# Two input slabs transposed by TensorE ahead of four chained expert layers

## The chip, the core and the metric

The kernel runs on one core of a Trainium2 chip. The metric is the device time of one execution in microseconds. Before the change it is 1421.62 us (median of three runs, 1421.21 to 1421.64).

## The reference, cut to what matters

Four layers are chained on x of shape (2, 8, 512, 256) in float32. Each one normalises x in groups of two slabs, applies an expert MLP with its own weights for each of 8 experts, and adds the result to x:

```python
def _gn(v, G=4, eps=1e-05):          # groups of 2 of the 8 channels, over 2 x 512 x 256 values
    g = v.reshape(B_, G, C_ // G, H_, W_)
    m = jnp.mean(g, axis=(2, 3, 4), keepdims=True)
    s = jnp.var(g, axis=(2, 3, 4), keepdims=True)
    return ((g - m) / jnp.sqrt(s + eps)).reshape(v.shape)
...
h = jnp.einsum('ebnd,edh->ebnh', xe, w1) + b1[:, None, None, :]     # 256 -> 1024
h = jax.nn.gelu(h)
out = jnp.einsum('ebnh,ehd->ebnd', h, w2) + b2[:, None, None, :]    # 1024 -> 256
...
x = x + _L0_conv_ref(_gn(x), ...)    # then L1, L2 (no biases, exact GELU) and L3
```

A slab is one (batch, channel) pair: 512 tokens of 256 values, 512 KB. There are 16.

## The kernel before, in words

All 16 slabs stay in SBUF with the features on the partitions: feature 2p + c of token t is at partition p, column c * 512 + t (`resid`, and `x0` for slabs 0 to 7). Matrix products in full precision are made of three products of rounded parts: a value is split into a high part (rounded to fp32r) and a low part (value minus high part), and each product is hi*hi + hi*lo + lo*hi. ACT rounds the weights (`round_half`, L482) and makes the high part of the hidden values (`gelu`, L476; L477 makes the unrounded GELU); POOL subtracts to make the low parts of the weights (`lo_part`, L269) and normalises the input (`normalise`, L276 to L283); DVE makes the low part of the hidden values (`low_hidden`, L590), adds the results to the residual (`add_out`) and takes statistics (`statistics`, L527 and L529).

The work is a list of tiles (g, j, k): g is one of 32 (layer, expert) pairs, j one of its two slabs, k one of 8 blocks of 128 hidden units. `hidden(n)` makes 6 matmuls of 512 columns into `hid_ps` (2 halves c of the contraction, 3 products each, L382 to L384), `second(n)` 6 into `out_ps` (L400 to L402). TensorE's order is hidden(0), hidden(1), hidden(2), then second(n - 3) and hidden(n) in turn. Semaphores hold the order between engines; each engine runs its own list, written out by hand.

Before the first tile stands a start-up that every engine has its part in:

- SP issues loads in the order: slabs 0 and 1 (`load_pair(0)`, four DMAs a slab, L196), the first halves of w1 and w2 (L186, L190), slabs 8 and 9 (`load_pair(4)`), the second halves, then group 1. A slab goes to `blocks` in pieces of 256 bytes, so that DVE's transposes of 32x32 blocks put the features on the partitions.
- DVE takes the statistics of slab 0, transposes it (`turn_x`, L546), takes those of slab 1, makes the deviations from the group's mean (L644 to L649), transposes slab 1, makes the variance (L654), copies the biases out of PSUM (L657, L658), and then normalises slab 0 in two halves of 512 columns for the first tiles (L663 to L667: value, high part, low part), each with a signal `xn_first`. Then come the statistics of slabs 8 and 9 and the first `low_hidden`.
- TensorE runs 22 warm-up products on the identity (each fp32, so two passes: 44 instructions, L429), the sums over partitions for mean (L435) and variance (L440), the transposes of the biases (L445, L447), 11 more fillers (L451, 22 passes), and then tile 0. Tile 0 waits for `w1_ready`, and for `xn_first` 1 ahead of its half c = 0 and 2 ahead of c = 1.
- POOL makes the low part of the first half of w1, then the power that gives 1/sd (`x_deviation`, L326); after `xn_first` 2 the low parts of w2 and of the second halves follow.

Of the kernel before, what the change touches and what calls it, by code (L numbers as in the profile page):

```python
# [31 lines left out]
WARM_UP = 11  # L32
# [31 lines left out]
def conv_layers(nc, x, w1s, b1s, w2s, b2s, out):  # L64

    x_v = x.rearrange("b e (t r) (q d) -> (b e) q r t d", r=B, q=Q)
    out_v = out.rearrange("b e (t r) (q d) -> (b e) q r t d", r=B, q=Q)
    w1_v = [w.rearrange("e (p c) f -> e p c f", c=C) for w in w1s]
# [3 lines left out]
    with ctx:  # L72
# [51 lines left out]
        bias_ps = out_ps[:, J - 1, C - 1, :]  # L124
# [9 lines left out]
        x_taken = sem("x_taken")  # L134
        means_spread = sem("means_spread")
# [7 lines left out]
        w2_rounded = sem("w2_rounded")  # L143
        w1_ready = sem("w1_ready")
# [36 lines left out]
        def _(sp):  # L181
            def load_half(g, h):
                layer, e = divmod(g, E)
                if g > 0:
                    sp.wait_ge(w1_ready, 2 * g - 1 + h)
                sp.dma_start(w1_raw[:, :, h * HALF * P:(h + 1) * HALF * P],  # L186
                             w1_v[layer][e, :, :, h * HALF * P:(h + 1) * HALF * P]).then_inc(w1_loaded[h], 16)
                if g > 0:
                    sp.wait_ge(w2_ready, 2 * g - 1 + h)
                sp.dma_start(w2_raw[:, h * HALF:(h + 1) * HALF, :],  # L190
                             w2_v[layer][e, :, h * HALF:(h + 1) * HALF, :]).then_inc(w2_loaded[h], 16)

            def load_slab(pair, i):
# [25 lines left out]
            load_half(1, 1)  # L219
            sp.wait_ge(x_taken, 4)  # L220
            load_pair(5)
            sp.wait_ge(x_taken, 6)
            load_pair(2)
            load_half(2, 0)
            sp.wait_ge(x_taken, 8)
# [5 lines left out]
            sp.wait_ge(x_taken, 10)  # L231
# [24 lines left out]
        def _(pool):  # L256
# [72 lines left out]
            lo_part(0, 0, w1_half, w1_rounded, w1_ready)  # L329
# [6 lines left out]
            pool.wait_ge(x_taken, 3)  # L336
            normalise(0, 1)
            for g in range(G - 1):
# [11 lines left out]
                if g == 0:  # L350
                    pool.wait_ge(x_taken, 4)
                if g == 1:
                    x_deviation(2)
                    pool.wait_ge(x_taken, 8)
                if g == 3:
                    x_deviation(3)
                    pool.wait_ge(x_taken, S)
# [9 lines left out]
        def _(pe):  # L367
            def hidden(n):
# [4 lines left out]
                if k % HALF == 0 and j == 0:  # L373
                    pe.wait_ge(w1_ready, 2 * g + k // HALF + 1)
# [32 lines left out]

            def spread_means(job):
# [3 lines left out]
                pe.wait_ge(x_stats, X_JOB_STATS[job])  # L412
                o = small_ps[:, at:at + n].rearrange("p (h s) -> p h s", h=h1 - h0)
# [28 lines left out]
            mm.then_inc(vars_spread, 1)  # L442
            pe.wait_ge(bias_loaded, 16 * 4)
# [6 lines left out]
            for _ in range(WARM_UP):  # L450
                nc.tensor.matmul(hid_ps[:, 0, 0:P], ident, ident, start=True, stop=True)  # L451
# [13 lines left out]
        def _(act):  # L465
# [17 lines left out]

            for i, b in enumerate(b1s):
# [6 lines left out]
            nc.scalar.activation(act_first[:, :], minus_half[:, 0, 0:1], GELUS[0])  # L491
            round_half(0, 0, w1_half, w1_loaded, w1_rounded)
            round_half(0, 0, w2_half, w2_loaded, w2_rounded)
            act.wait_ge(bias_ready, 1)
# [28 lines left out]
        def _(dve):  # L523
# [7 lines left out]
            def x_statistics(m):  # L531
# [3 lines left out]
                place, count = stage_of[pair]  # L535
                dve.wait_ge(x_loaded[place][i], 16 * Q * count)
                half = T // C
                statistics([stages[place][:, i, c * half:(c + 1) * half, :] for c in range(C)],
                           x_mv[:, slab // E, slab % E, :], x_stats)
# [99 lines left out]
            turn_x(0)  # L639
# [15 lines left out]
            n1, n2 = 2 * E * K, 2 * E * C  # L655
            dve.wait_ge(bias_turned, 1)
            nc.vector.tensor_copy(b1_cols[:, :], bias_ps[:, 0:n1])  # L657
            nc.vector.tensor_copy(b2_cols[:, :], bias_ps[:, n1:n1 + n2]).then_inc(bias_ready, 1)  # L658

            dve.wait_ge(x_norms, 1)  # L660
            halves = [slice(c * N, (c + 1) * N) for c in range(C)]
            for toks in halves:
# [5 lines left out]
                                        ALU.subtract).then_inc(xn_first, 1)  # L668
            x_statistics(2)
# [82 lines left out]
```

## Time and profile before

| | |
|---|---|
| median of 3 runs | 1421.62 us |
| the profiled execution | 1423.76 us |
| its span, first to last instruction | 1421.9 us |
| mean granted TensorE clock | 0.997 of full |
| busy: TensorE, DVE, ACT, POOL | 1411.2, 588.6, 732.8, 629.9 us |

The rows that follow come from the profiled execution, whose own time is 2.1 us above the median of the runs. In a row of the timeline, the first number is the start from the beginning of the span and the second the time from the start to the end of the group; in square brackets stands the idle time of the engine before it and what ended that. Matmuls are pipelined, so a duration on PE can reach into that of the next.

### The profile page before, as it was taken

Reading aid. Unit: us, or ns where it says so; the run is one execution under the profiler, and the core shown is the slowest. Engines: PE = TensorE matmul, PEld = TensorE weight load, DVE = VectorE, ACT = ScalarE, POOL = GpSimd, SP = SyncE. Lnnn points to the kernel's source line nnn. Section 1 sums busy time; section 2 is a strip of 40 time slices with the busy share of each in tenths; the row PEclk is TensorE's granted clock in tenths of the full one; section 3 lists DMA queues with packets and bytes.
Section 4 is the critical chain, followed back from the end, with each engine's and each line's share of the span. In section 5 each row is a group of like instructions: output and inputs, shape, how many; then the busy total and the mean of one; then the engine's idle time right before and its main releaser. Section 6 shows DMA issues by size and latency. Waiting matters only on the chain.

```text
span 1421.9 us, 16186 instructions
## 1 busy us (share of the span) xinstructions
PE 1411.2 (99%) x6329; PEld 1173.0 (82%) x6329; DVE 588.6 (41%) x956; ACT 732.8 (52%) x1172; POOL 629.9 (44%) x401
## 2 busy tenths in 40 slices
PE   8999999999999999999999999999999999999998
PEld 7888888888888888888888888888888888888888
DVE  5766543344443344432444423444334444234443
ACT  3555555555554454554544544545545555555554
POOL 4455443443724554254542545425543473354420
PEclk9999999999999999999999999999999999999999
DMA  9551111102111021111112112111120331232311
GB/s 216 106 126 45 45 60 35 56 30 59 60 58 31 30 74 45 59 31 58 47 43 60 51 39 60 44 46 59 30 59 30 89 89 42 77 89 66 84 30 30
DMA packets 119117, 85.03 MB, mean 60 GB/s; under 512 B 69744, under 2 KB 102656, under 8 KB 119040
## 3 DMA queue, kind: packets, MB, share of 16 engines
q1 hardware_dynamic: 118304, 83.77, 21.7%
q8 instruction: 50, 0.82, 0.2%
q10 hardware_dynamic: 736, 0.21, 0.1%
q14 instruction: 27, 0.22, 0.1%
HBM read 75.58 MB, written 8.39 MB: 59 GB/s over the span
## 4 chain that ended last, share of the span: by engine, by line
PE 98%; DMA 0%; SPq 0%; DVE 0%; POOL 0%; issue 0%; ACT 0%; DVEq 0%; POOLq 0%
PE hid_ps L382 16%; PE hid_ps L383 16%; PE hid_ps L384 16%; PE out_ps L400 16%; PE out_ps L402 16%; PE out_ps L401 16%; DMA w_raw<-w 0%; SPq L196 0%; POOL w_lo L269 0%; ACT w_hi L482 0%; DVE blocks L627 0%; DVE xn_lo L667 0%; POOL rstd L326 0%; DVE resid L663 0%; DVE resid L603 0%
## 5 line engine op out<-in xcount | busy, mean ns | idle before, releaser
L590 DVE TENSOR_TENSOR h_lo<-hid_ps,h_hi 128x512 fp32r<-128x512 f32 (+1 forms) x520 | 355.1, 683 | 802.9 <-ACT hid_ps L477 802.6
L269 POOL TENSOR_TENSOR w_lo<-w_raw,w_hi 128x1024 fp32r<-128x1024 f32 x128 | 310.0, 2426 | 536.8 <-ACT w_hi L482 533.2
L382 PE MATMUL hid_ps<-xn_hi,w_hi 128*128 128x512 f32 (+1 forms) x1040 | 402.9, 387 | 2.5 <-DVE xn_lo L667 2.4
L383 PE MATMUL hid_ps<-xn_lo,w_hi 128*128 128x512 f32 (+1 forms) x1040 | 402.4, 387 | 0.0
L384 PE MATMUL hid_ps<-xn_hi,w_lo 128*128 128x512 f32 (+1 forms) x1040 | 402.2, 387 | 0.0
L400 PE MATMUL out_ps<-h_hi,w_hi 128*128 128x512 f32 (+1 forms) x1040 | 401.6, 386 | 0.0
L401 PE MATMUL out_ps<-h_lo,w_hi 128*128 128x512 f32 (+1 forms) x1040 | 401.2, 386 | 0.0
L402 PE MATMUL out_ps<-h_hi,w_lo 128*128 128x512 f32 (+1 forms) x1040 | 401.2, 386 | 0.0
L476 ACT ACTIVATE h_hi<-hid_ps,b_cols 128x512 fp32r<-128x512 f32 (+1 forms) x264 | 178.8, 677 | 319.7 <-PE hid_ps L384 319.7
L476 ACT ACTIVATE h_hi<-hid_ps 128x512 fp32r<-128x512 f32 x256 | 153.2, 599 | 351.8 <-PE hid_ps L384 351.8
L382 PEld LDWEIGHTS hid_ps<-xn_hi,w_hi 128*128 128x128 f32 x1040 | 196.0, 188 | 42.8 <-issue 2.6
L384 PEld LDWEIGHTS hid_ps<-xn_hi,w_lo 128*128 128x128 f32 x1040 | 196.0, 188 | 39.6
L383 PEld LDWEIGHTS hid_ps<-xn_lo,w_hi 128*128 128x128 f32 x1040 | 196.0, 188 | 39.3
L402 PEld LDWEIGHTS out_ps<-h_hi,w_lo 128*128 128x128 f32 x1040 | 195.4, 188 | 39.2
L401 PEld LDWEIGHTS out_ps<-h_lo,w_hi 128*128 128x128 f32 x1040 | 195.4, 188 | 39.2
L400 PEld LDWEIGHTS out_ps<-h_hi,w_hi 128*128 128x128 f32 x1040 | 195.3, 188 | 39.3
L477 ACT ACTIVATE hid_ps<-hid_ps,b_cols 128x512 f32<-128x512 f32 (+1 forms) x264 | 169.1, 640 | 0.0
L283 POOL TENSOR_TENSOR xn_lo<-x_cur,xn_hi 128x1024 fp32r<-128x1024 f32 x63 | 151.8, 2409 | 9.6 <-issue 0.4
L477 ACT ACTIVATE hid_ps<-hid_ps 128x512 f32<-128x512 f32 x256 | 151.9, 593 | 0.0
L482 ACT ACTIVATE w_hi<-w_raw 128x1024 fp32r<-128x1024 f32 x128 | 140.0, 1094 | 8.3 <-DMA w_raw<-w 8.3
L276 POOL TENSOR_SCALAR x_cur<-resid,neg_mean,rstd 128x1024 f32<-128x1024 f32 x56 | 67.4, 1204 | 11.4 <-issue 10.7
L527 DVE BATCH_NORM_STATS2 bn<-resid 128x6 f32<-128x512 f32 x108 | 69.5, 686 | 5.3 <-issue 0.4
(69 smaller groups left out, 307.1 us busy)
## 6 DMA issues: line engine op xcount, KB each, us to landing
w_raw<-w SPq DMA_DIRECT2D x128, 512.0 KB, 4.0
out<-blocks SPq DMA_DIRECT2D x60, 128.0 KB, 2.5
blocks<-x SPq DMA_DIRECT2D x32, 128.0 KB, 3.5
resid<-x SPq DMA_DIRECT2D x24, 128.0 KB, 4.6
x<-x SPq DMA_DIRECT2D x8, 128.0 KB, 4.7
out<-blocks SPq DMA_DIRECT2D x6, 64.0 KB, 2.1
out<-blocks ACTq DMA_DIRECT2D x2, 64.0 KB, 2.2
resid<-b ACTq DMA_DIRECT2D x2, 32.0 KB
```

The source lines that it names most:

```text
L269: nc.gpsimd.tensor_tensor(lo, raw, hi.bitcast(F32), ALU.subtract).then_inc(ready, 1)
L283: nc.gpsimd.tensor_tensor(xn_lo[:, g % 2, j, :], x_cur[:, :], xn_hi[:, g % 2, j, :].bitcast(F32), ALU.subtract).then_inc(xn_ready, 1)
L382: nc.tensor.matmul(o, w1_hi[:, c, cols], hi, start=(c == 0), stop=False)
L383: nc.tensor.matmul(o, w1_hi[:, c, cols], lo, start=False, stop=False)
L384: mm = nc.tensor.matmul(o, w1_lo[:, c, cols], hi, start=False, stop=(c == C - 1))
L400: nc.tensor.matmul(o, w2_hi[:, k, c, :], hi, start=(k == 0), stop=False)
L401: nc.tensor.matmul(o, w2_hi[:, k, c, :], lo, start=False, stop=False)
L402: mm = nc.tensor.matmul(o, w2_lo[:, k, c, :], hi, start=False, stop=(k == K - 1))
L476: nc.scalar.activation(h_hi[:, n % LAG, 0:t1 - t0], o, GELUS[layer], bias=bias)
L477: nc.scalar.activation(o, o, GELUS[layer], bias=bias).then_inc(gelu_done, 1)
L482: nc.scalar.activation(hi, raw, ACT.Copy).then_inc(rounded, 1)
L590: nc.vector.tensor_tensor(h_lo[:, n % LAG, 0:t1 - t0], hid_ps[:, n % LAG, 0:t1 - t0], h_hi[:, n % LAG, 0:t1 - t0].bitcast(F32), ALU.subtra ...
```

## The change

Slabs 0 and 1 are loaded as they lie in memory: partition p holds tokens 4p to 4p + 3 with all their 256 features, 4 KB in one piece, one DMA a slab. TensorE transposes them in blocks of 128x128 (eight a slab) into `out_ps`, and ACT copies the result to `x0`. The statistics of these slabs read the rows. TensorE runs 8 warm-up products, and fillers in places between. The transposes of the biases come after those of slab 1 and write to `small_ps`; ACT copies them out. The low part of the first half of w1 is made by DVE in two pieces, one for each half of the contraction, with a signal `w1_first`: the first ahead of the normalisation of slab 0, the second behind it. The load of the second half of w1 comes ahead of slabs 8 and 9. Counts and stage numbers in the waits follow.

```diff
-WARM_UP = 11
+WARM_UP = 8
+FILL = 6
+    x_r = x.rearrange("b e (p a) d -> (b e) p a d", p=P)
-        bias_ps = out_ps[:, J - 1, C - 1, :]
+        bias_ps = small_ps[:, 0:256]
...
+        x_rows = blocks[:, :, :, :].rearrange("p j t w -> p j (t w)").rearrange("p j (a d) -> p j a d", d=D)
-        stage_of = [(0, 1), (0, 2), (0, 3), (0, 4), (1, 1), (1, 2), (1, 3), (2, 1)]
+        stage_of = [None, (0, 1), (0, 2), (0, 3), (1, 1), (1, 2), (1, 3), (2, 1)]
...
+            def load_rows(i):
+                sp.dma_start(x_rows[:, i, :, :], x_r[i, :, :, :]).then_inc(x_loaded[0][i], 16)
-            load_pair(0)
+            load_rows(0)
+            load_rows(1)
             load_half(0, 0)
+            load_w1(0, 1)
             load_pair(4)
-            load_half(0, 1)
+            load_w2(0, 1)
             load_half(1, 0)               # its w1 part now waits for w1_first, 2
-            sp.wait_ge(x_taken, 2)
+            sp.wait_ge(x_stats, 2)
+            sp.wait_ge(rows_turned, 2)
             load_pair(1)
...
-            lo_part(0, 0, w1_half, w1_rounded, w1_ready)          # POOL
             x_deviation(0).then_inc(x_norms, 1)
             pool.wait_ge(xn_first, 2)
             lo_part(0, 0, w2_half, w2_rounded, w2_ready)
...
                     if n == 0:                                    # TensorE, hidden(n)
                         pe.wait_ge(xn_first, c + 1)
+                        pe.wait_ge(w1_first, c + 1)
...
+            def turn_rows(i):
+                for c in range(C):
+                    for a in range(N // P):
+                        tr = nc.tensor.transpose(out_ps[:, i, c, a:N:N // P], x_rows[:, i, a, c:D:C], ident)
+                tr.then_inc(rows_turned, 1)
...
-            for _ in range(2 * WARM_UP):
-                nc.tensor.matmul(small_ps[:, 0:P], ident, ident, start=True, stop=True)
+            keep_warm(WARM_UP)             # so many products ident x ident into hid_ps
+            pe.wait_ge(x_loaded[0][0], 16)
+            turn_rows(0)
+            keep_warm(2)
+            pe.wait_ge(x_stats, 2)
             for i in range(2):
-                if i == 0:
-                    pe.wait_ge(x_stats, 1)
-                else:
-                    pe.wait_ge(x_stats, 2)
                 mm = nc.tensor.matmul(small_ps[:, 256:257], spread[:, :], x_mv[:, 0, i, 0:1], ...)
             mm.then_inc(means_spread, 1)
+            keep_warm(2)
             pe.wait_ge(devs_made, 1)
...
             mm.then_inc(vars_spread, 1)
+            pe.wait_ge(x_loaded[0][1], 16)
+            turn_rows(1)
+            pe.wait_ge(x_vars, 1)
             pe.wait_ge(bias_loaded, 16 * 4)
...
-            for _ in range(WARM_UP):
-                nc.tensor.matmul(hid_ps[:, 0, 0:P], ident, ident, start=True, stop=True)
+            keep_warm(FILL)
...
+            def keep_rows(i):                                     # ACT
+                act.wait_ge(rows_turned, i + 1)
+                for c in range(C):
+                    op = nc.scalar.activation(x0[:, i, c * N:(c + 1) * N], out_ps[:, i, c, :], ACT.Copy)
+                op.then_inc(rows_kept, 1)
...
+            keep_rows(0)
             round_half(0, 0, w1_half, w1_loaded, w1_rounded)
+            keep_rows(1)
             round_half(0, 0, w2_half, w2_loaded, w2_rounded)
+            act.wait_ge(bias_turned, 1)
+            nc.scalar.activation(b1_cols[:, :], bias_ps[:, 0:n1], ACT.Copy)
+            nc.scalar.activation(b2_cols[:, :], bias_ps[:, n1:n1 + n2], ACT.Copy).then_inc(bias_ready, 1)
...
             x_statistics(0)                                       # DVE
-            turn_x(0)
             x_statistics(1)
...
-            turn_x(1)
             dve.wait_ge(vars_spread, 1)
             nc.vector.tensor_scalar(v, small_ps[:, 272:273], -1.0, EPS, ALU.mult, ALU.add).then_inc(x_vars, 1)
-            dve.wait_ge(bias_turned, 1)
-            nc.vector.tensor_copy(b1_cols[:, :], bias_ps[:, 0:n1])
-            nc.vector.tensor_copy(b2_cols[:, :], bias_ps[:, n1:n1 + n2]).then_inc(bias_ready, 1)
+            def first_low(c):
+                raw, hi, lo = w1_half(0)
+                return nc.vector.tensor_tensor(lo[:, c, :], raw[:, c, :], hi[:, c, :].bitcast(F32),
+                                               ALU.subtract).then_inc(w1_first, 1)
+            dve.wait_ge(w1_rounded, 1)
+            first_low(0)
+            dve.wait_ge(rows_kept, 1)
             dve.wait_ge(x_norms, 1)
             for toks in halves:
                 ...                        # normalise, round, subtract, signal xn_first
+            first_low(1)
             x_statistics(2)
             x_statistics(3)
```

## Rows read from the trace of the kernel before

**Rows 1.** The page: span, and part 4, the chain's shares by engine.

```profile
span 1421.9 us, 16186 instructions
...
PE 98%; DMA 0%; SPq 0%; DVE 0%; POOL 0%; issue 0%; ACT 0%; DVEq 0%; POOLq 0%
```

**Rows 2.** The chain in order of time: start us, us, engine or transfer and line.

```profile
0.72 0.38 SPq L196
...
4.92 6.95 DMA w_raw<-w
11.90 1.07 ACT w_hi L482
13.11 2.01 POOL w_lo L269
...
15.44 0.59 POOL rstd L326
16.06 0.55 DVE resid L663
...
18.02 0.77 PE hid_ps L382
...
23.43 0.43 PE hid_ps L384
...
24.92 0.23 PE hid_ps L382
```

**Rows 3.** The timeline, 0 to 26 us: start, us, engine, line, instructions.

```profile
6.06 1.29 DVE L527 BATCH_NORM_STATS2 bn<-blocks 128x6 f32<-128x512 f32 x2 [6.06 <-DMA blocks<-x]
7.42 0.21 DVE L529 BATCH_NORM_AGGREGATE x_mv<-bn 128x2 f32<-128x12 f32 x1
...
10.93 0.23 DVE L644 TENSOR_SCALAR x_dev<-x_mv,small_ps 128x2 f32<-128x2 f32 x1 [0.48 <-PE small_ps L435]
...
11.67 1.29 DVE L546 STREAM_TRANSPOSE x<-blocks 128x512 f32<-128x512 f32 x2
...
11.81 0.61 PE L440 MATMUL small_ps<-x_dev,spread 128*128 128x1 f32 x4 [0.92 <-DVE x_dev L649]
...
12.89 0.12 DVE L654 TENSOR_SCALAR x_var<-small_ps 128x1 f32<-128x1 f32 x1
...
18.90 0.69 DVE L667 TENSOR_TENSOR xn_lo<-resid,xn_hi 128x512 fp32r<-128x512 f32 x1
...
19.67 2.42 POOL L269 TENSOR_TENSOR w_lo<-w_raw,w_hi 128x1024 fp32r<-128x1024 f32 x1 [3.65 <-DVE xn_lo L667]
...
21.40 0.69 ACT L476 ACTIVATE h_hi<-hid_ps,b_cols 128x512 fp32r<-128x512 f32 x1 [6.33 <-PE hid_ps L384]
...
22.83 0.64 DVE L590 TENSOR_TENSOR h_lo<-hid_ps,h_hi 128x512 fp32r<-128x512 f32 x1
...
25.59 0.48 PE L400 MATMUL out_ps<-h_hi,w_hi 128*128 128x512 f32 x1
```

**Rows 4.** The timeline of TensorE ahead of tile 0.

```profile
12.28 0.31 PE L445 MATMUL out_ps<-resid 128*128 128x128 f32 x1
...
12.85 2.72 PE L451 MATMUL hid_ps<-resid 128*128 128x128 f32 x22
```

**Rows 5.** Windows: stretch, length, busy time (instructions) by engine, granted clock, DMA share, GB/s.

```profile
2.00:8.00 6.00, 5.99 (x30) 6.00 (x31) 1.87 (x4) 1.49 (x2) 0.00 (x0) 1.00 1.08 210
8.00:12.00 4.00, 2.45 (x22) 2.28 (x21) 3.28 (x10) 0.10 (x1) 0.00 (x0) 1.00 1.07 286
...
17.50:18.00 0.50, 0.00 (x0) 0.01 (x1) 0.50 (x2) 0.00 (x0) 0.00 (x0) 0.70 1.44 306
...
24.50:25.00 0.50, 0.50 (x4) 0.40 (x3) 0.00 (x0) 0.50 (x2) 0.50 (x1) 0.97 1.02 362
```

**Rows 6.** The timeline of POOL and of DVE, 45 to 49 us.

```profile
45.28 2.41 POOL L283 TENSOR_TENSOR xn_lo<-x_cur,xn_hi 128x1024 fp32r<-128x1024 f32 x1
...
46.12 2.12 DVE L552 COPY resid<-x 128x1024 f32<-128x1024 f32 x1
```

More of the change, by code:

```diff
@@ L134, in conv_layers @@
         x_taken = sem("x_taken")
+        rows_turned = sem("rows_turned")
+        rows_kept = sem("rows_kept")
         means_spread = sem("means_spread")
@@ L143, in conv_layers @@
         w2_rounded = sem("w2_rounded")
+        w1_first = sem("w1_first")
         w1_ready = sem("w1_ready")
@@ L181, in _, with load_w1, load_w2 @@
         def _(sp):
-            def load_half(g, h):
+            def load_w1(g, h):
                 layer, e = divmod(g, E)
-                if g > 0:
-                    sp.wait_ge(w1_ready, 2 * g - 1 + h)
+                if g == 1 and h == 0:
+                    sp.wait_ge(w1_first, C)
+                elif g > 0:
+                    sp.wait_ge(w1_ready, 2 * g - 2 + h)
                 sp.dma_start(w1_raw[:, :, h * HALF * P:(h + 1) * HALF * P],
                              w1_v[layer][e, :, :, h * HALF * P:(h + 1) * HALF * P]).then_inc(w1_loaded[h], 16)
+            def load_w2(g, h):
+                layer, e = divmod(g, E)
                 if g > 0:
@@ L191, in load_half @@
                              w2_v[layer][e, :, h * HALF:(h + 1) * HALF, :]).then_inc(w2_loaded[h], 16)
+            def load_half(g, h):
+                load_w1(g, h)
+                load_w2(g, h)
             def load_slab(pair, i):
@@ L230, in _ @@
             load_pair(7)
-            sp.wait_ge(x_taken, 10)
+            sp.wait_ge(x_taken, 8)
             load_pair(3)
@@ L335, in _ @@
             x_deviation(1)
-            pool.wait_ge(x_taken, 3)
+            pool.wait_ge(x_taken, 1)
             normalise(0, 1)
@@ L350, in _ @@
                 if g == 0:
-                    pool.wait_ge(x_taken, 4)
+                    pool.wait_ge(rows_kept, 2)
+                    pool.wait_ge(x_taken, 2)
                 if g == 1:
                     x_deviation(2)
-                    pool.wait_ge(x_taken, 8)
+                    pool.wait_ge(x_taken, 6)
                 if g == 3:
                     x_deviation(3)
-                    pool.wait_ge(x_taken, S)
+                    pool.wait_ge(x_taken, S - 2)
                 normalise(g + 1, 0)
@@ L372, in hidden @@
                     pe.wait_ge(xn_ready, J * g + j)
-                if k % HALF == 0 and j == 0:
-                    pe.wait_ge(w1_ready, 2 * g + k // HALF + 1)
+                if k % HALF == 0 and j == 0 and n > 0:
+                    pe.wait_ge(w1_ready, 2 * g + k // HALF)
                 cols = slice(k * P, (k + 1) * P)
@@ L412, in spread_means @@
                 pe.wait_ge(x_stats, X_JOB_STATS[job])
+                pe.wait_ge(bias_ready, 1)
                 o = small_ps[:, at:at + n].rearrange("p (h s) -> p h s", h=h1 - h0)
@@ L427, in _, with keep_warm @@
             pe.wait_ge(ident_set, 2)
-            for _ in range(2 * WARM_UP):
-                nc.tensor.matmul(small_ps[:, 0:P], ident, ident, start=True, stop=True)
+            def keep_warm(times):
+                for _ in range(times):
+                    nc.tensor.matmul(hid_ps[:, 0, 0:P], ident, ident, start=True, stop=True)
+            keep_warm(WARM_UP)
[3 more added lines that the diff above has]
+            pe.wait_ge(x_stats, 2)
             for i in range(2):
-                if i == 0:
-                    pe.wait_ge(x_stats, 1)
-                else:
-                    pe.wait_ge(x_stats, 2)
                 mm = nc.tensor.matmul(small_ps[:, 256:257], spread[:, :], x_mv[:, 0, i, 0:1], start=(i == 0),
@@ L534, in x_statistics @@
                 slab = 2 * pair + i
[L535 to L539, printed above, removed]
+                if pair == 0:
+                    dve.wait_ge(x_loaded[0][i], 16)
+                    held = x_rows[:, i, :, :]
+                    half = D // P
+                    chunks = [held[:, c * half:(c + 1) * half, :] for c in range(C)]
+                else:
+                    place, count = stage_of[pair]
+                    dve.wait_ge(x_loaded[place][i], ROWS_IN[place] + 16 * Q * count)
+                    half = T // C
+                    chunks = [stages[place][:, i, c * half:(c + 1) * half, :] for c in range(C)]
+                statistics(chunks, x_mv[:, slab // E, slab % E, :], x_stats)
             def turn_x(m):
```

9 lines of the change are left out of this document (5 added, 4 removed).

## The prediction, made before the changed kernel ran

> **What bounds the kernel now.** I read four views in this order. The page first: of a span of 1421.9 us nearly the whole of the chain that ended last is TensorE [rows 1]. A chain of matmuls back to back can only shrink if it starts earlier or if its matmuls run at the higher clock, and all edits of this change sit ahead of the first 25 us, so everything is decided there. Then the chain in order of time [rows 2]: it reaches the first real matmul (hidden, tile 0) at 18.02 us, by way of eight x loads issued at half a microsecond each (0.72 to 4.92), the first half of w1 (6.95 us from issue to use, at 11.87), its rounding on ACT, its low part on POOL (13.11 to 15.12), the power for 1/sd behind that on POOL (15.44) and the normalisation of the first half slab on DVE (16.06 on). Third, the timeline [rows 3]: the variance was ready at 13.01, so POOL's low part, not the statistics, held the power back by 2.4 us. Fourth, the windows [rows 5]: TensorE stood still from 15.57 (end of its fillers, 12.85 + 2.72, [rows 4]) to 18.02; the granted clock was 0.70 in 17.5 to 18.0 and 0.97 in 24.5 to 25.0, between these it is the lower level (1.2 GHz), and a matmul of 512 columns took 0.43 us there against 0.23 after [rows 2].
>
> A fixed point for the sum: the first matmul into out_ps starts at 25.59 [rows 3]. Ahead of it stand, in both kernels, three hidden tiles of six matmuls. From there on the order of work is unchanged and matmuls follow one another, so the gain is the distance by which this point moves.
>
> **The change part by part.**
>
> *Loads.* Ahead of w1 stand two issues of x in place of eight. Eight took 4.2 us [rows 2]; two take about 1.1, so w1 is issued near 1.8 in place of 4.92. Data began to move at 2.0 us. While x came in pieces of 256 bytes the core moved 210 GB/s (2 to 8 us), while weights came in pieces of 1 and 2 KB 286 (8 to 12) [rows 5]. Pieces of 4 KB don't occur; I take 286, the nearest, with 210 and the best short window, 362, as ends. Slab 0 was used at 6.06 [rows 3], when 0.85 MB had moved, 0.25 MB more than itself and the biases (0.60). With that lead slab 0 lands at 5.0 and slab 1 (1.13 + 0.25 MB) at 2.0 + 4.8 = 6.8 us (5.8 to 8.6). w1 makes it 1.65 MB, with a lead of 0.25 or of the 0.7 that it had at 11.87: 8.6 to 10.2; I take 9.5. The second half of w1 now goes ahead of pair 4: 2.7 MB at 286, then pair 4's 1.05 MB and the lead at 210, which lands slab 8 at 15.1 and slab 9 at 17.6.
>
> *Statistics to variance.* DVE's transposes of slabs 0 and 1 (1.29 us for one slab) go. From the landing of slab 1: statistics 1.57 (as 6.06 to 7.63); both mean products now wait for both slabs, four passes as in the variance product, 0.61 plus 0.10 of handing over; deviations to the start of the variance product 0.88 (10.93 to 11.81); that product 0.65; variance 0.12, no longer behind a transpose (it came at 12.89, the product had ended at 12.42) [rows 3]. Sum 3.93: variance at 10.75.
>
> *Power and first low part.* POOL is free now, so the power (0.59, [rows 2]) can start at once, beside DVE's new low part of w1, 128x512 from two SBUF operands: 0.69, from the same operation on xn [rows 3]. In parallel, normalisation starts 0.8 us after the variance; one after the other, 1.4. The trace has a pair that excluded each other: a DVE copy begun at 46.12 took 2.12 us and ended 0.55 us after POOL's subtraction of 45.28 to 47.69 [rows 6]. That is nearer to "one after the other"; I take 1.35, so normalisation starts at T = 12.1 (was 16.06). w1 is rounded at 9.5 + 1.1 = 10.6; at its late end the power goes first and the low part second, and T is the same.
>
> The Trainium skill (SBUF — State Buffer, "SBUF: two separate sides") says the same of such a pair: a DVE operation with two SBUF inputs and a GpSimd operation that reads SBUF hold one lock, each for its whole instruction. By it the step is the 1.4; without it T would come 0.55 earlier.
>
> *Second low part.* xn's two halves are ready at T + 1.9 and T + 3.53 (16.06 to 18.0 and 19.59). The low part for the second half of the contraction stands behind both on DVE: 0.75 more, so the fourth matmul may start at 16.4 (was T + 3.6, 19.65). The first three can go at 14.05, and TensorE idles between.
>
> *TensorE ahead of it.* 22 warm-up products become 8. Sixteen transposes come in, eight per slab, unpriced in this shape; nearest rows: one 128x128 transpose, 0.31 by itself, and one pass of the fillers, 2.72 / 22 = 0.124 [rows 4]. I take 0.2. The first eight end about 7.1, and ACT's copies out of PSUM (two at 0.69, [rows 3]) at 8.5, before w1 lands. The second eight stand behind the variance product: 10.65 + 1.6 = 12.25; biases 0.57 (12.28 to 12.85); six fillers, twelve passes, 1.5 at the higher clock or 2.8 at the lower (times 0.43 / 0.23). So the first three real matmuls start between 14.3 and 15.6 and end between 15.0 and 16.9: at worst 0.5 us of this stands on the path, and transposes at 0.31 add 0.9.
>
> *Bias copies* go from DVE to ACT, behind the second rounding; ACT has nothing else until the first GELU, after 17, and the copies end about 15.5. Without that cover they would cost 0.5.
>
> *DVE behind the second low part.* Statistics of slabs 8 and 9 (19.59 to 22.83, 3.24 us) and the first low hidden part (0.64) [rows 3]: 16.3 + 3.24 + 0.64 = 20.2, out_ps at 20.3. Before, TensorE at the lower clock hid these; now they are the next thing late. Slab 9 is wanted at 17.9 and estimated for 17.6.
>
> *TensorE itself:* from 16.4, fifteen matmuls at 0.23 and the product of means: 3.45 + 0.35, 20.2. Each that runs at the lower clock adds 0.2, at most 3.0.
>
> *Sum.* DVE and TensorE both give 20.2 to 20.3; with half of the 0.5 for fillers, 20.5. Gain 25.59 - 20.5 = 5.1 us. The profiled execution took 1423.76 (span 1421.9 and 1.9 around it), so 1418.7 for it; the median of the runs, 1421.62, is 2.1 lower, and 1421.6 - 5.1 = **1416.5**. POOL's next low parts and the normalisation of slab 8 shift with the rest.
>
> **The rivals.**
>
> *Clock.* Between 5.4 and 12.8 us TensorE has little but transposes and one-column products. After 18.02 it took 6.5 us of work until the clock rose (24.5, [rows 2, 5]). If it is low when the fillers start at 12.8 and takes as long, it rises at 19.3: fillers to 15.6, first three to 16.9, 5.6 matmuls at 0.43 to 19.3, 9.4 at 0.23 to 21.5, and 0.35: 21.8, gain 3.8, **1417.8**. With all eighteen low: 23.7, 1419.7. For it: the fall at about 17.7, 2.1 us after the fillers stopped. Against it: 8 to 12 us held only 2.45 us of TensorE work, and the clock stayed at 1.00 [rows 5]. The Trainium skill (TensorE: Matmul & The Clock Gate, "Part 4: PE-mode transpose") holds that transposes don't count as a busy TensorE; no row here shows that, and by it this rival would be the likeliest.
>
> *Loads late.* At 210 GB/s throughout, slab 1 lands at 8.6 and T is 13.9; slab 9, 4.0 MB from 2.0 on, lands at 21, its statistics (1.6) end at 22.7 and out_ps starts at 23.4: gain 2.2, **1419.4**. For it: the rate of the x pieces before. Against it: 286 as soon as the pieces were larger.
>
> *POOL takes the lock first (the other side).* When xn's second half is done, POOL starts its low part of w2 (19.67, 0.08 us after xn_lo's end, 2.42 long, [rows 3]), and DVE's second low part is due there too. If POOL starts first and the two exclude each other as in [rows 6], DVE waits 2.4 us: the fourth matmul starts at 18.9, TensorE has stood for up to 3.9 us, longer than the 2.45 after which it ran at the lower clock, and fifteen matmuls at 0.43 and 0.35 give 25.7: **1421.7**, 0.1 slower. It decides as soon as DVE's instruction starts after POOL's. Against it: DVE's has no wait ahead of it, POOL's has a semaphore.
>
> *It does nothing:* the end is set elsewhere, 1421.6. Against it, the chain.
>
> **How the numbers follow.** Forecast 0.63 (own range 1415.0 to 1418.0: slab 1 at 5.8 and no lock give out_ps at 18.9, gain 6.7; transposes at 0.31 and TensorE low through fillers and first three give 21.9). Clock 0.17, loads 0.10, lock 0.07, nothing 0.03. A measurement here can tell about 0.2%, 2.8 us, so 1418.8. Faster: the forecast, most of the clock case, a third of the loads: 0.81. Same: the rest of these and nearly all of the last two, 0.16. Slower 0.03. The range, 1415.0 to 1419.2, leaves out the lock, "nothing" and the far ends of loads and clock.
>
> **What would show it.** w1 rounded at 10.6; the variance at 10.8; power and first low part one behind the other; normalisation at 12.1; the fourth matmul at 16.4; matmuls there at 0.23 or 0.43, with the granted clock of 15 to 20 us; out_ps at 20.5, held by DVE's low hidden part. I am wrong if out_ps starts after 22.8, or if a new wait of TensorE appears behind it.

## The result, and the profile after

The changed kernel takes 1418.95 us (median of 18 executions, 1418.30 to 1421.36) against 1421.57 (18 executions, 1420.87 to 1422.84): ratio 0.9983 (95% interval [0.9976, 0.9990]), 2.6 us faster. The forecast was 1416.5, so the direction and the range held and the size did not: about half of the 5.1 us that the sum promised came in the median. The profiled execution took 1418.86, with a span of 1417.0.

The page of the changed kernel (span, then the shares of the chain that ended last), to set beside [rows 1]:

```profile
span 1417.0 us, 16161 instructions
...
PE 98%; SPq 1%; DVE 0%; DMA 0%; DVEq 0%; issue 0%
```

The chain in order of time (start, us, engine or transfer, line), which answers to [rows 2]:

```profile
13.62 3.96 DMA resid<-x
...
20.18 1.31 DVE x_dev L627
...
22.08 0.38 PE small_ps L459 x2
...
22.81 0.23 PE hid_ps L410
```

POOL's low part, the power and the wait for the first half of w1 are gone from it. What ends last now is the landing of slab 9, its statistics on DVE (17.67 in the timeline below), and then a one-column DVE operation of 1.31 us, x_dev (the deviations of slabs 8 and 9 from their group's mean), of which the forecast knows nothing. Matmuls follow one another at 0.23, in tile 0 too; in [rows 2] it was 0.43 until 24.5 us.

The timeline of the changed kernel over the same stretch as [rows 3] (start, us, engine, line, instructions, in brackets the idle time before and who ended it):

```profile
4.72 1.29 DVE L582 BATCH_NORM_STATS2 bn<-blocks 128x6 f32<-128x512 f32 x2 [4.72 <-DMA blocks<-x]
...
9.12 1.06 ACT L525 ACTIVATE w_hi<-w_raw 128x1024 fp32r<-128x1024 f32 x1 [0.73 <-DMA w_raw<-w]
...
10.17 0.16 DVE L713 TENSOR_SCALAR x_var<-small_ps 128x1 f32<-128x1 f32 x1 [0.70 <-PE small_ps L480]
10.24 0.68 DVE L718 TENSOR_TENSOR w_lo<-w_raw,w_hi 128x512 fp32r<-128x512 f32 x1
10.48 0.88 POOL L352 TENSOR_TENSOR rstd<-x_var,minus_half 128x1 f32<-128x1 f32 x1 [8.56 <-DVE x_var L713]
...
11.48 0.55 DVE L727 TENSOR_SCALAR resid<-x,neg_mean,rstd 128x512 f32<-128x512 f32 x1 [0.55 <-POOL rstd L352]
...
14.93 0.68 DVE L718 TENSOR_TENSOR w_lo<-w_raw,w_hi 128x512 fp32r<-128x512 f32 x1
15.09 2.82 POOL L295 TENSOR_TENSOR w_lo<-w_raw,w_hi 128x1024 fp32r<-128x1024 f32 x1 [3.73 <-DVE xn_lo L731]
...
15.76 0.47 PE L409 MATMUL hid_ps<-xn_hi,w_hi 128*128 128x512 f32 x1 [1.44 <-DVE w_lo L718]
...
17.67 1.29 DVE L582 BATCH_NORM_STATS2 bn<-resid 128x6 f32<-128x512 f32 x2 [0.40 <-DMA resid<-x]
...
19.09 2.39 POOL L295 TENSOR_TENSOR w_lo<-w_raw,w_hi 128x1024 fp32r<-128x1024 f32 x1 [1.18 <-ACT w_hi L525]
19.16 0.64 DVE L651 TENSOR_TENSOR h_lo<-hid_ps,h_hi 128x512 fp32r<-128x512 f32 x1
...
19.94 0.47 PE L427 MATMUL out_ps<-h_hi,w_hi 128*128 128x512 f32 x1 [0.26 <-DVE h_lo L651]
...
20.18 1.38 DVE L627 TENSOR_TENSOR x_dev<-x_mv,neg_mean 128x1 f32<-128x1 f32 x2
...
22.33 0.48 PE L409 MATMUL hid_ps<-xn_hi,w_hi 128*128 128x512 f32 x1
```

Normalisation starts at 11.48 (16.06 before), the fourth matmul at 15.76, the first into out_ps at 19.94 (25.59 before, [rows 3]), held 0.26 us by DVE's low hidden part as foretold. Behind it x_dev starts 1.09 us after POOL's low part and ends 0.08 after it: two operations on one column that took 1.38 us. TensorE waits 0.52 us for what follows from it (start at 22.08), and the fourth hidden tile begins at 22.33.

The windows (length, busy time by engine, granted clock, DMA share, GB/s) show 312 GB/s where [rows 5] had 210, with x in rows of 4 KB and more of the weights already within these six microseconds, and the higher clock over tile 0:

```profile
2.00:8.00 6.00, 5.71 (x28) 5.52 (x29) 2.99 (x6) 2.18 (x4) 0.00 (x0) 1.00 0.89 312
...
16.00:19.00 3.00, 3.00 (x14) 2.45 (x14) 2.49 (x5) 2.21 (x4) 1.91 (x1) 1.00 0.91 283
```

### The profile page after: what moved, and what is told of

Its sections match the earlier page's. It is cut to its first block, busy times and chain, and to the rows that moved or that the text cites. A ratio compares the mean times of both kernels' runs of the same rounds, so it can differ in the third digit from the quotient of the medians.

```text
span 1417.0 us, 16161 instructions
## 1 busy us (share of the span) xinstructions
PE 1407.2 (99%) x6315; PEld 1169.2 (83%) x6315; DVE 588.9 (42%) x952; ACT 734.8 (52%) x1178; POOL 627.5 (44%) x400
## 4 chain that ended last, share of the span: by engine, by line
PE 98%; SPq 1%; DVE 0%; DMA 0%; DVEq 0%; issue 0%
PE out_ps L427 16%; PE out_ps L429 16%; PE out_ps L428 16%; PE hid_ps L409 16%; PE hid_ps L411 16%; PE hid_ps L410 16%; SPq L214 1%; DMA resid<-x 0%; DVE x_dev L627 0%; SPq L197 0%; DVE blocks L688 0%; SPq L219 0%; DVE bn L582 0%; PE small_ps L459 0%; DVEq L583 0%
```

## The experiments

In the runs below the median stands first, the lowest and highest execution in round brackets, and the ratio to before on the same chip with its 95% interval in square ones. One oddity came first: the profiled execution of before took 1423.76, longer than each of its 18 timed executions. Against that execution the change gained 4.9 (span 1421.9 to 1417.0), against the median 2.6. Theory A, as tested below: the lower clock that [rows 2, 5] show on tile 0 belongs to that one execution; usually it falls where it costs less, so the gain against the median never held those 2 us. Its rival R: the usual execution of before pays for the lower clock too, and the changed kernel loses its gain later.

**The kernel before, profiled a second time** (no edit).

> The kernel before, unchanged, to see its executions one by one. Theory A (the profiled execution of before was not like its usual ones): the stretch at the lower clock from 17.7 to 24.5 us is missing or shorter in most executions, which then end near a span of 1419.7 us (1421.6 as time), and this new profile, if it is such a one, has out_ps start near 23.6 us, held by DVE's first low hidden part (ends 23.47 in the old profile) in place of 25.59. Rival R (the profile costs 2.1 us, and the clock falls in every execution): the clock falls again at about 17.7 us, out_ps starts at 25.6 and the span is 1421.9 us.

Measured: 1421.29 (1420.70 to 1422.25), span 1419.9. Its timeline:

```profile
10.98 1.06 ACT L482 ACTIVATE w_hi<-w_raw 128x1024 fp32r<-128x1024 f32 x1 [6.39 <-DMA w_raw<-w]
...
12.56 4.26 PE L451 MATMUL hid_ps<-resid 128*128 128x128 f32 x22
...
15.13 0.55 DVE L663 TENSOR_SCALAR resid<-x,neg_mean,rstd 128x512 f32<-128x512 f32 x1 [2.08 <-POOL rstd L326]
...
18.72 0.50 PE L382 MATMUL hid_ps<-xn_hi,w_hi 128*128 128x512 f32 x1 [0.70 <-DVE xn_lo L667]
...
22.69 0.47 PE L400 MATMUL out_ps<-h_hi,w_hi 128*128 128x512 f32 x1 [0.16 <-DVE h_lo L590]
...
23.04 1.51 DVE L566 TENSOR_TENSOR x_dev<-x_mv,neg_mean 128x1 f32<-128x1 f32 x2
...
25.32 0.48 PE L382 MATMUL hid_ps<-xn_hi,w_hi 128*128 128x512 f32 x1
```

Its windows:

```profile
12.00:14.00 2.00, 2.00 (x11) 1.84 (x11) 1.05 (x5) 0.96 (x2) 1.81 (x1) 0.60 0.95 175
14.00:16.00 2.00, 2.00 (x12) 2.00 (x12) 0.80 (x2) 0.21 (x1) 1.09 (x2) 0.55 1.15 210
...
17.00:22.00 5.00, 4.21 (x17) 3.23 (x18) 4.52 (x10) 2.21 (x4) 2.44 (x1) 1.00 0.78 256
```

The lower clock is there, at 0.60 and 0.55, but on the fillers of 12 to 16 us (4.26 us in place of 2.72, [rows 4]); tile 0 runs at 1.00. This execution, whose time of 1421.75 lies among the timed ones, is as theory A has it; how usual it is, one profile can't say. From it to the changed kernel the out_ps point moves 22.69 to 19.94 and the fourth hidden tile 25.32 to 22.33, 3.0 us; the spans differ by 2.9; the two profiles of before lie 1.92 apart at the fourth hidden tile and 2.0 in their spans.

The clock is not all that differs. out_ps came 0.9 earlier than the 23.6 that theory A expected, because the first half of w1 came earlier: ACT began to round it at 10.98, in the first profile at 11.90 [rows 2], and normalisation began at 15.13 in place of 16.06. In the three variants of before that follow, with the same loads up to there, the rounding began at 9.97 to 10.42; the first profile is the late one.

And x_dev collides here with POOL's subtraction of 22.07 to 24.46 (1.51), and TensorE waits 0.76 us for what follows from it. In the first profile x_dev came when POOL had ended:

```profile
23.68 2.38 POOL L269 TENSOR_TENSOR w_lo<-w_raw,w_hi 128x1024 fp32r<-128x1024 f32 x1 [1.59 <-ACT w_hi L482]
...
26.24 0.23 DVE L566 TENSOR_TENSOR x_dev<-x_mv,neg_mean 128x1 f32<-128x1 f32 x2
...
27.24 0.48 PE L382 MATMUL hid_ps<-xn_hi,w_hi 128*128 128x512 f32 x1
```

So that wait is not new, it was only absent from the first profile.

**Before, with 20 rounds of the second filler loop in place of 11**, to keep TensorE busy until tile 0.

```diff
-            for _ in range(WARM_UP):
+            for _ in range(20):
```

> The kernel before with 20 fillers in place of 11 after the biases, so that TensorE works until about 17.5 us and never stands still ahead of tile 0. Theory A (usual executions of before keep the clock up, or lose little by it): time within 0.5 us of the kernel before, 1421.6; matmuls of tile 0 at 0.23 us, out_ps at about 23.6 us, held by DVE. Rival R (the clock falls in every execution of before): 15 matmuls come 0.2 us earlier each, but DVE holds out_ps at 23.6, so 2.0 us faster, 1419.6.

Measured: 1422.50 (1420.99 to 1424.22), ratio 1.0007 [0.9999, 1.0016], 1.0 slower than before beside it (1421.47), with an interval that reaches to no difference. The timeline:

```profile
13.25 7.24 PE L451 MATMUL hid_ps<-resid 128*128 128x128 f32 x40
...
20.25 0.47 PE L382 MATMUL hid_ps<-xn_hi,w_hi 128*128 128x512 f32 x1
```

Both expectations missed. The fillers did not keep the clock up in this execution: it was 0.50 from 12 to 18 us, on the fillers, which took 0.18 each and themselves held back the first matmul to 20.25, when the first half of xn had been ready at 16.18. So R's 2 us were not gained, but its condition was not met either, and what speaks against R is the second profile of before. The profiled execution took 1423.99, the second longest of its eleven; why the others were slower than before as well is not shown.

**Before, with POOL's first low part of w1 moved to DVE** (the part alone, without the new loads).

```diff
 # POOL
-            lo_part(0, 0, w1_half, w1_rounded, w1_ready)
             x_deviation(0).then_inc(x_norms, 1)
 # SP and PE wait for w1_first in place of w1_ready
 # DVE
+            dve.wait_ge(w1_rounded, 1)
+            first_low(0)
             dve.wait_ge(x_norms, 1)
...
+            first_low(1)
             x_statistics(2)
```

> The kernel before with one part of the change: the low part of the first half of w1 on DVE in two pieces, POOL free for the power; loads and transposes as before. Theory (the loads as rows carry most of the gain): variance at 13.0, first piece to 13.8, power to 14.4, normalisation from 14.5 in place of 16.06; DVE then needs 3.53 + 0.75 + 3.24 + 0.64 us, out_ps at about 22.8 against 23.6 with the clock up: 0.8 us faster, 1420.8. Rival (taking POOL's low part off the path is the whole gain): 2.6 us faster, 1419.0.

Measured: 1421.08, ratio 0.9998 [0.9989, 1.0007]: 0.4 faster than before beside it, not to be told from nothing. The timeline:

```profile
12.67 0.58 POOL L329 TENSOR_TENSOR rstd<-x_var,minus_half 128x1 f32<-128x1 f32 x1 [10.75 <-DVE x_var L657]
12.78 0.68 DVE L665 TENSOR_TENSOR w_lo<-w_raw,w_hi 128x512 fp32r<-128x512 f32 x1
...
17.67 0.47 PE L385 MATMUL hid_ps<-xn_hi,w_hi 128*128 128x512 f32 x1 [1.46 <-DVE w_lo L665]
...
20.76 0.64 DVE L593 TENSOR_TENSOR h_lo<-hid_ps,h_hi 128x512 fp32r<-128x512 f32 x1
...
22.90 0.48 PE L403 MATMUL out_ps<-h_hi,w_hi 128*128 128x512 f32 x1
```

Here power and low part lay side by side, 0.58 and 0.68, and neither grew. The fourth matmul waits 1.46 for DVE's second low part and is still 1.05 earlier than the 18.72 of before's second profile. Behind it this execution lost that to the clock: the matmuls of tile 0 took 0.43 from 18.27 to 21.25, so out_ps came at 22.90, 1.5 us after DVE's low hidden part had ended. The theory's 1420.8 is nearer to the time than the rival's 1419.0.

**Before, with the power ahead of POOL's low part.**

```diff
-            lo_part(0, 0, w1_half, w1_rounded, w1_ready)
             x_deviation(0).then_inc(x_norms, 1)
+            lo_part(0, 0, w1_half, w1_rounded, w1_ready)
```

> The kernel before with two POOL instructions exchanged: the power for 1/sd ahead of the low part of w1. Theory of exclusion (DVE operations on SBUF wait while POOL's subtraction runs): power to 13.7, normalisation's first operation at 13.8, but POOL's low part runs 13.7 to 16.1 and DVE's rounding copy waits for its end, so xn's first half is ready near 17.3 in place of 17.95: about 0.6 us faster, 1421.0. Rival (no exclusion): xn's first half at 15.6, tile 0 at 16.2 when the low part ends, out_ps at 21.3, 2.3 us faster, 1419.3.

Measured: 1422.41 (1421.99 to 1422.99), ratio 1.0006 [0.9997, 1.0015], 0.9 slower than before beside it, with an interval that reaches to no difference. The timeline:

```profile
13.39 2.35 POOL L269 TENSOR_TENSOR w_lo<-w_raw,w_hi 128x1024 fp32r<-128x1024 f32 x1
13.45 2.57 DVE L663 TENSOR_SCALAR resid<-x,neg_mean,rstd 128x512 f32<-128x512 f32 x1 [0.43 <-POOL rstd L326]
```

The normalisation, one tensor input with a scalar per partition, began 0.06 after POOL's subtraction and took 2.57 in place of 0.55. The theory of exclusion had foreseen this for the rounding copy behind it, and xn's first half was ready at 17.28, as it said. Its gain of 0.6 did not come, because it was reckoned from the first profile, where that half was ready at 17.87; in the second it was ready at 16.94. Putting the low part behind the power gives nothing: it then falls on the normalisation.

**Changed, with the first low part back on POOL.**

```diff
+            lo_part(0, 0, w1_half, w1_rounded, w1_ready)
             x_deviation(0).then_inc(x_norms, 1)
 # DVE
-            dve.wait_ge(w1_rounded, 1)
-            first_low(0)
...
-            first_low(1)
 # SP and PE wait for w1_ready in place of w1_first
```

> The changed kernel with one part undone: the low part of the first half of w1 is POOL's again, one instruction ahead of the power; rows, transposes and loads stay changed. Theory (DVE's two pieces are worth a microsecond once the loads are early): w1 is rounded at 10.2, POOL's low part runs to 12.7, the power to 13.3, normalisation starts at 13.4 in place of 11.5 and needs no second piece; DVE: 13.4 + 3.53 + 3.24 + 0.64 = 20.8, out_ps at 20.9 in place of 19.9: 1.0 us slower than the changed kernel, about 1419.9. Rival (slab 9's landing at 17.6 and the later wait on the deviations hide it): no difference, 1418.9.

Measured: 1419.93 (1419.42 to 1421.77), ratio 0.9991 [0.9982, 1.0000]. The timeline:

```profile
10.38 2.36 POOL L292 TENSOR_TENSOR w_lo<-w_raw,w_hi 128x1024 fp32r<-128x1024 f32 x1 [8.46 <-ACT w_hi L522]
...
13.39 0.55 DVE L717 TENSOR_SCALAR resid<-x,neg_mean,rstd 128x512 f32<-128x512 f32 x1 [3.28 <-POOL rstd L349]
...
20.16 0.64 DVE L648 TENSOR_TENSOR h_lo<-hid_ps,h_hi 128x512 fp32r<-128x512 f32 x1
```

The time is the expected one: of the 2.5 us about half (1421.17 to 1419.93, 1.2) comes from the loads and transposes together, the other 1.0 to 1.3 from the low part on DVE, which alone was worth 0.4. Normalisation came 1.9 later than in the changed kernel and DVE's low hidden part 1.0 later (20.16 and 19.16): the second low part and the wait for slab 9 no longer stand between them. The profiled execution took 1420.77, 0.8 more than the median, and had the lower clock on tile 0 (0.50 over 17 to 20 us); its out_ps came at 22.09 and not at the 20.9 expected.

**Changed, with pair 4 loaded ahead of the second half of w1**, to bring slab 9 earlier.

```diff
-            load_w1(0, 1)
             load_pair(4)
+            load_w1(0, 1)
```

> The changed kernel with the load of the second half of w1 behind slabs 8 and 9 again, as before the change. Theory L (the next bound is DVE's deviations, which wait for POOL's subtraction that runs from 19.1 to 21.5): slab 9 lands earlier, DVE loses its wait of 0.40 us and out_ps starts up to 0.3 us earlier, but the deviations still wait until 21.5 and the fourth hidden tile still starts near 22.3: no difference, 1418.9. Rival S (slab 9's landing is the bound): the fourth hidden tile 0.4 us earlier, 1418.5.

Measured: 1418.78 (1418.60 to 1419.66), ratio 0.9983 [0.9974, 0.9992]: nothing. The timeline says why:

```profile
19.05 2.39 POOL L295 TENSOR_TENSOR w_lo<-w_raw,w_hi 128x1024 fp32r<-128x1024 f32 x1 [1.17 <-ACT w_hi L525]
...
20.03 1.50 DVE L627 TENSOR_TENSOR x_dev<-x_mv,neg_mean 128x1 f32<-128x1 f32 x2
...
22.30 0.47 PE L409 MATMUL hid_ps<-xn_hi,w_hi 128*128 128x512 f32 x1
```

out_ps came 0.34 earlier (19.60), x_dev still ended with POOL's subtraction, TensorE waited 0.85 in place of 0.52, and the fourth hidden tile stayed where it was. In this execution the bound behind out_ps is POOL's low part, not slab 9. The two lie close together, though: in the second profile of the changed kernel (further below) DVE waited for slab 9 until 18.09, out_ps came at 20.36, TensorE had no wait for x_dev, and the fourth hidden tile began at 22.12. So taking away one of the two alone gains little.

**Changed, fillers as transposes only**, so that nothing but transposes and one-column products runs on TensorE ahead of tile 0.

```diff
-                for _ in range(times):
-                    nc.tensor.matmul(hid_ps[:, 0, 0:P], ident, ident, start=True, stop=True)
+                for _ in range(2 * times):
+                    nc.tensor.transpose(hid_ps[:, 0, 0:P], ident, ident)
```

> The changed kernel with every filler product (identity times identity, two passes) replaced by two transposes of the identity, one pass each, so that TensorE has nothing but transposes and one-column products until tile 0. Theory T (transposes hold the clock like products): as the changed kernel, granted clock 1.00 from 13 to 19 us, matmuls of tile 0 at 0.23 us, 1418.9. Rival U: the clock is at its lower level when tile 0 starts, fifteen matmuls from 15.8 at 0.43 us and it rises some us later: out_ps near 22 in place of 19.9, about 2 us slower, 1421. The Trainium skill (TensorE: Matmul & The Clock Gate, Part 4: PE-mode transpose) states what U rests on, that transposes don't count as a busy TensorE.

Measured: 1418.64, ratio 0.9985 [0.9976, 0.9993], as the changed kernel. The timeline:

```profile
2.01 3.64 PE L466 MATMUL hid_ps<-resid 128*128 128x128 f32 x16 [2.01 <-POOL resid L287]
...
11.52 1.53 PE L466 MATMUL hid_ps<-resid 128*128 128x128 f32 x12
```

A window of tile 0:

```profile
16.00:17.00 1.00, 1.00 (x6) 0.83 (x5) 1.00 (x2) 0.55 (x1) 1.00 (x1) 1.00 0.63 109
```

With transposes alone ahead of it tile 0 ran at a granted clock of 1.00, its matmuls followed one another at 0.23, and a transpose fell from 0.23 to 0.13 on the way, nearly as far apart as a matmul's 0.43 and 0.23. The granted clock reads 1.00 over 2 to 6 us as well, where a transpose still took 0.23; so it is the durations that show the rise. The rule that the prediction took from the Trainium skill (TensorE: Matmul & The Clock Gate, "Part 4: PE-mode transpose"), that transposes don't count as a busy TensorE, isn't borne out for these 128x128 transposes of 4-byte data.

**Changed, second means later**: slab 9's statistics go behind the first low hidden part on DVE and the deviations of slabs 8 and 9 behind the second, and the product of means goes behind the first out_ps group on TensorE, so that out_ps doesn't wait for slab 9 and x_dev comes after POOL's low part.

```diff
 # DVE
-            x_statistics(3)
...
                     if i == 0:
-                        x_deviations(1)
+                        x_statistics(3)
                     if i == 1:
+                        x_deviations(1)
                         turn_x(2)
+                    if i == 2:
                         x_variances(1)
 # PE: spread_means(1) behind second(0), was behind hidden(2); spread_vars(1) one tile later
```

> The changed kernel with DVE's and TensorE's order around the second group changed: the first low hidden part ahead of the statistics of slab 9, the product of means one tile later (between the first matmuls into out_ps and the fourth hidden tile), the deviations after the second low hidden part, the product of variances one tile later. Theory (TensorE's waits of 0.26 and 0.52 us and the 0.35 of the product of means ahead of out_ps are all that is left there): the low hidden part ends near 18.8, out_ps starts near 19.4 without a wait, the fourth hidden tile at 21.1 in place of 22.3, and the next two tiles follow without a wait: 1.0 to 1.2 us faster than the changed kernel, 1417.8. Rival (the deviations, or POOL's normalisation of slab 8 behind them, become late in turn): a new wait of TensorE of about as much at the fifth or ninth hidden tile, 1418.9.

Measured: 1417.27 (1417.00 to 1420.49), ratio 0.9974 [0.9965, 0.9984], 3.9 under before beside it; the changed kernel was 2.6 under its own, so this is 1.3 better by the ratios and 1.7 by the medians. The theory had 1417.8. The timeline:

```profile
15.45 0.47 PE L409 MATMUL hid_ps<-xn_hi,w_hi 128*128 128x512 f32 x1 [1.45 <-DVE w_lo L720]
...
18.95 0.39 PE L427 MATMUL out_ps<-h_hi,w_hi 128*128 128x512 f32 x1
...
20.65 0.48 PE L409 MATMUL hid_ps<-xn_hi,w_hi 128*128 128x512 f32 x1
...
21.30 0.23 DVE L629 TENSOR_TENSOR x_dev<-x_mv,neg_mean 128x1 f32<-128x1 f32 x2
```

Both waits are gone: out_ps follows without one, x_dev takes 0.23 with POOL idle, and the fourth hidden tile starts at 20.65 in place of 22.33. The run moves slab 9 and x_dev at once and doesn't tell what each is worth. Up to there one longer wait of TensorE is left, 1.45 for the second low part.

**Four kernels together**, on one chip: the changed one again, the second low part right behind the first, that together with the later means, and these two with pair 4 early.

```diff
             first_low(0)
+            first_low(1)
             dve.wait_ge(rows_kept, 1)
...
-            first_low(1)
             x_statistics(2)
```

> The changed kernel, unchanged, beside the three that follow, and a second profile of it. Theory A (what differs between executions of one kernel is where the clock's stretches at the lower level fall in the start-up): out_ps within 0.5 us of 19.9 and the fourth hidden tile within 0.5 us of 22.3 in this profile too, since the fillers leave DVE's work as the bound at either level; 1418.9. Rival: a stretch at the lower level that falls on tile 0 moves the fourth hidden tile by 1 us or more and the span with it.

> The changed kernel with the second low part of w1 on DVE right behind the first, ahead of the normalisation and not behind it. Theory (the second piece costs its 0.69 us on the path only because it stands behind xn; ahead of xn most of it lies beside POOL's power): the second piece ends at 11.6, normalisation starts at 11.6 in place of 11.5, the fourth matmul at 15.1 in place of 15.8; but the deviations still wait for POOL's subtraction, which also comes 0.6 earlier: 0.6 us faster than the changed kernel, 1418.3. Rival (slab 9's landing at 17.7 holds DVE's statistics and so the first low hidden part): no difference, 1418.9.

> The changed kernel with the later means of the run before (1417.3) and the second low part ahead of xn. Theory (with the statistics of slab 9 behind the first low hidden part, nothing but xn holds TensorE): fourth matmul at 15.1, out_ps at 18.3 and the fourth hidden tile at 20.0 in place of 20.65: 0.6 us faster than with later means alone, 1416.7. Rival (the landing of slabs 8 and 9 becomes the bound): 1417.3.

> The same as both_orders with slabs 8 and 9 loaded ahead of the second half of w1. Theory (slabs don't hold TensorE once both orders are changed): as both_orders, 1416.7. Rival (the landings do): 0.3 to 0.6 us faster than both_orders, 1416.3. Other side (the second half of w1 comes late for ACT's rounding behind the first GELU at 17.3): a wait of TensorE at the fifth hidden tile, 1417.5.

| kernel | median us | ratio to before (1421.16) | fourth matmul | out_ps | fourth hidden tile |
|---|---|---|---|---|---|
| changed, again | 1418.68 | 0.9981 [0.9972, 0.9990] | 15.57 | 20.36 | 22.12 |
| second low part first | 1418.39 | 0.9983 [0.9974, 0.9992] | 15.10 | 19.73 | 21.70 |
| with later means | 1417.14 | 0.9971 [0.9961, 0.9982] | 15.29 | 18.80 | 20.31 |
| and pair 4 early | 1417.00 | 0.9966 [0.9954, 0.9979] | 15.05 | 18.60 | 20.09 |

The fourth matmul in the timeline of the last:

```profile
15.05 0.51 PE L409 MATMUL hid_ps<-xn_hi,w_hi 128*128 128x512 f32 x1 [0.76 <-DVE xn_lo L734]
```

The changed kernel's second profile has both points within the 0.5 us expected; the granted clock was 1.00 in both, so what moved out_ps by 0.42 is slab 9, and the expectation's point about the clock was not tested. The second low part first brings the fourth matmul forward by 0.47, but by itself DVE then waits 0.75 for slab 9, and 0.3 of the 0.6 hoped for is left; on top of the later means it is worth 0.1, less than these runs can tell. The 1416.7 expected of both orders was missed by 0.4, and not by the rival's cause: DVE had no wait for slabs 8 and 9 there, and loading them earlier gave 0.14, again less than can be told. The last is the best kernel found: 4.2 us under before and 1.7 under the changed one on the same chip, nearly all of it from the later means.

## Why the prediction was right in direction and wrong in size

*The step that failed: "the median of the runs, 1421.62, is 2.1 lower, and 1421.6 - 5.1".* The sum was made from one execution, and the gain of 5.1 holds what that execution lost and the second one did not. At out_ps the two lie 2.90 apart (25.59 and 22.69): 0.93 because w1 came late, which shows at the fourth matmul (19.65 and 18.72), and 1.97 by the lower clock on tile 0. Behind out_ps the second lost 0.98 more, 0.76 of it the wait for x_dev, so 1.92 remain at the fourth hidden tile. That is nearly the 2.1 between profile and median, which were thus subtracted twice: once as the distance, once within the gain. From the second profile of before the gain is 2.75 at out_ps and 3.0 at the fourth hidden tile, and the medians give 2.6. That most executions resemble the second profile rather than the first is argued from these medians; a profile exists of two only.

Against its own execution the sum was close, 1418.7 foretold and 1418.86 measured, but by two misses that cancel: out_ps came 0.56 early, and 0.74 was lost behind it. That the time fell inside the range is luck too: 1418.95 lies outside the forecast's own 1415.0 to 1418.0, in the part that the range had for the clock and the late loads, and neither of these came.

*The fixed point.* "From there on the order of work is unchanged and matmuls follow one another" fell too. Against the first profile out_ps moved by 5.65, the fourth hidden tile by 4.91 (27.24 to 22.33): 0.74 was lost behind the point, 0.52 of it TensorE's wait for x_dev under POOL's low part. The prediction named "a new wait of TensorE behind it" as a sign of being wrong; it appeared. Against the second profile it costs nothing, as that has 0.76 there.

*The terms.*

| term | forecast | measured |
|---|---|---|
| slab 0 landed | 5.0 | 4.72 |
| w1 rounded | 10.6 | 10.18 |
| eight transposes of a slab | 1.6 | 1.72 and 1.18 |
| slab 1's statistics to variance | 3.93 | 3.95 |
| variance | 10.75 | 10.33 |
| variance to normalisation | 1.35 | 1.15 |
| normalisation (T) | 12.1 | 11.48 |
| T to fourth matmul | 4.3 | 4.28 |
| slab 9 landed | 17.6 | 17.67 |
| out_ps | 20.5 | 19.94 |

The loads were sized at 286 GB/s and moved 312 over 2 to 8 us; power and low part overlapped in part (0.88 for the power, not one behind the other); DVE's queue up to the fourth matmul and slab 9 came as worked out, and DVE's low hidden part held out_ps, as foretold. With DVE 0.6 early, slab 9 made it wait 0.40. These misses add up to 0.56 on the early side, and x_dev's wait took back nearly as much.

*The rivals.* The clock did not fall on tile 0 in the changed kernel's two profiles (1.00 over 16 to 19 us), though the loss exists: with the low part back on POOL one profile had it from 16.6 to 20 us, and with pair 4 early one had 0.50 over 11 to 13 us, on transposes and fillers, where it cost nothing (fourth matmul at 15.72). The loads were not late. The lock at the second low part was a matter of 0.16 us: DVE started first, at 14.93, POOL at 15.09 and took 2.82 in place of 2.4, 0.4 us that it waited rather than DVE; where POOL starts first the exclusion strikes, and that came at x_dev.

*What stays open:* why the stretch at the lower clock falls on the fillers in one execution of before and on tile 0 in another, and how often each occurs; no run here sets it. In the five profiles of before and its variants it lay on the fillers twice and on tile 0 three times. Nor is the first profile explained in full: of the 97 executions of before that were timed with the experiments, twelve had its mean clock of 0.997, and they took 1421.74 to 1422.43, at least 1.3 us less than its 1423.76.

## What to carry to other kernels

Before a sum is made from a profiled execution, set its time against the timed runs: where it is longer than all of them, find what the surplus is (here a stretch at the lower clock and a late load of w1) and take it out of the gain before subtracting from the median. When a start is brought forward, follow the late engine's queue past the fixed point: moving a few small steps on DVE and one load gave another 1.7 us, against 2.6 for the whole change. And look for a long subtraction on POOL beside any short DVE operation that TensorE waits for.

## What the runs showed of the hardware

POOL's subtraction of two SBUF tensors shuts out more than large DVE operations. Two one-column operations (x_dev) took 1.38, 1.50 and 1.51 us beside it and 0.23 without it, and a normalisation with one tensor input took 2.57 in place of 0.55. In all nine profiles in which x_dev began 0.2 us or more ahead of the subtraction's end, it ended 0.08 or 0.09 after that end. Not every DVE operation is held: beside the same subtractions the low hidden part, with one input in PSUM, took its usual 0.64 (19.16 in the changed kernel), and the statistics, with one input, their usual 1.29 (15.71).

A one-column power on POOL is a mild neighbour, and it matters who starts first: it took 0.58 in the five profiles in which it began ahead of DVE's low part of w1, and 0.88 to 0.99 in the four in which it began behind; DVE's operation kept its 0.7 for a half each time.

The Trainium skill (SBUF — State Buffer, "SBUF: two separate sides") holds that such a lock binds a DVE operation with two SBUF inputs, or one in a mode that uses two ports, for its whole length. The rows of x_dev agree, down to one column (0.23 became up to 1.51); which of the two kinds the normalisation of 2.57 us is, no row tells. The power agrees in part: behind DVE's low part it grew to 0.88 (the changed kernel), but ahead of it, 0.58 beside 0.68 (before with the low part on DVE), neither was shut out.

Fillers aren't free when the clock is low: 22 passes took 4.26 us in place of 2.72, and 40 took 7.24 and delayed tile 0 in the execution that was profiled. Over 2 to 8 us x in rows of 4 KB, with weights behind it, moved at 312 GB/s, where the pieces of 256 bytes had moved at 210; what the size of the pieces alone is worth, no run separates.
